# A decoder layer on one core: P V issued for two rows of keys at a time, the end of the cross-attention rearranged, gate and up weights loaded ahead

**Profile.** The page is one execution under the profiler, slowest core; times in us unless marked ns, Lnnn a source line. Parts: engine busy times, 40 slices in busy tenths (PEclk is TensorE's granted clock), DMA queues, the critical chain, the costliest instruction groups (busy, mean ns, idle before and its releaser), DMA issues. The chain is left out here.

```text
span 1417.0 us, 15096 instructions
## 1 busy us (share of the span) xinstructions
PE 1207.2 (85%) x5410; PEld 598.2 (42%) x5410; DVE 858.4 (61%) x1070; ACT 624.1 (44%) x1050; POOL 695.3 (49%) x383
## 2 busy tenths in 40 slices
PE   5988897757889999999999999998546888888875
PEld 2433343324534454444444454442213554554553
DVE  0768587862756556765566656661127767776762
ACT  0243233221355555465545545465023556555544
POOL 1010011100368688776667887778305556555652
PEclk8999898977899999999999999999668999999997
DMA  9465153404120113011030111000050000000000
GB/s 327 133 271 171 67 193 98 153 22 120 36 92 24 46 35 94 18 28 38 21 93 23 46 35 34 5 20 1 0 182 0 9 16 8 16 16 15 8 15 23
DMA packets 43736, 90.53 MB, mean 64 GB/s; under 512 B 6328, under 2 KB 22588, under 8 KB 43088
## 3 DMA queue, kind: packets, MB, share of 16 engines
q1 hardware_dynamic: 33904, 53.88, 13.0%
q0 software_dynamic: 6048, 32.25, 6.2%
q10 hardware_dynamic: 3712, 3.48, 0.7%
HBM read 59.15 MB, written 12.47 MB: 51 GB/s over the span
## 5 line engine op out<-in xcount | busy, mean ns | idle before, releaser
L936 DVE TENSOR_REDUCE c_mx<-c_ps_mx 128x1 f32<-128x1024 f32 x256 | 305.3, 1213 | 175.9 <-PE c_ps_mx L857 174.3
L762 ACT ACTIVATE c_probs<-c_ps_s 128x512 f32<-128x512 f32 x512 | 294.8, 599 | 258.4 <-PE c_ps_s L868 241.2
L711 POOL TENSOR_TENSOR c_acc<-c_acc,c_probs 128x1024 f32<-128x1024 f32 x160 | 375.2, 2383 | 9.6 <-ACT c_probs L762 9.0
L868 PE MATMUL c_ps_s<-c_q,c_k 128*128 128x512 f32 x512 | 272.3, 553 | 26.9 <-ACT c_probs L762 17.7
L278 PE MATMUL a_ps_qkv<-a_w_qkv,a_xT 128*128 128x512 f32 x384 | 177.7, 624 | 16.1 <-DMA a_xT<-in_xT_t 8.1
L868 PEld LDWEIGHTS c_ps_s<-c_q,c_k 128*128 128x128 f32 x512 | 94.2, 190 | 201.7 <-ACT c_probs L762 136.2
L857 PE MATMUL c_ps_mx<-c_k,c_q 101*128 101x512 f32 x512 | 168.2, 410 | 11.0 <-DMA c_q<-c_q_lo 9.4
L711 POOL TENSOR_TENSOR c_acc<-c_probs 128x1024 f32<-128x1024 f32 x32 | 75.4, 2379 | 203.1 <-PE c_ps_job L835 144.7
L881 PE MATMUL c_ps_pv<-c_probs,c_v 128*32 128x512 f32 x1024 | 138.4, 613 | 1.8 <-ACT c_probs L762 1.8
L278 PEld LDWEIGHTS a_ps_qkv<-a_w_qkv,a_xT 128*128 128x128 f32 x384 | 76.8, 202 | 113.1 <-issue 95.3
L857 PEld LDWEIGHTS c_ps_mx<-c_k,c_q 101*128 101x128 f32 x512 | 96.6, 194 | 49.6 <-issue 17.8
(11 more groups left out here) (155 smaller groups left out, 1734.8 us busy)
## 6 DMA issues: line engine op xcount, KB each, us to landing
a_w_raw<-in_w_ffn POOLq DMA_DIRECT2D x32, 768.0 KB, 6.2
ctxT<-in_ctxT SPq DMA_DIRECT2D x4, 2048.0 KB, 9.4
c_q<-c_q_hi SPq DMA_DIRECT2D x128, 64.0 KB
w_quantized<-a_w_ints POOLq DMA_DIRECT2D x18, 384.0 KB, 2.8
c_k<-c_k_hi SPq DMA_DIRECT2D x32, 128.0 KB
c_q<-c_q_lo SPq DMA_DIRECT2D x64, 64.0 KB
out<-f_res SPq DMA_DIRECT2D x16, 256.0 KB, 2.0
a_w_qkv<-in_w_qkv SPq DMA_DIRECT2D x3, 1024.0 KB, 11.6
```

Of the source, the lines that this page charges most:

```text
L711: nc.gpsimd.tensor_tensor(to, old, pair_tile(n), ALU.add).then_inc(summed, 1)
L762: nc.scalar.activation(exp_tile(n), ps_s[n % 2][:], ACT.Exp).then_inc(exp_done, 1)
L868: nc.tensor.matmul(ps_s[n % 2][:], k[:, g, kt * P:(kt + 1) * P], q[:, g, j, :], start=True, stop=True).then_inc(s_done, 1)
L936: nc.vector.tensor_reduce(out=mx[:, i % 2, m:m + 1], in_=ps_mx[m % 2][:], axis=AX.X, op=ALU.max).then_inc(mx_taken, 1)
```

**Starting point.**

| what | value |
| --- | --- |
| runs | 1417.66 us median of 3 (1413.38 to 1418.14) |
| the profiled execution | 1418.76 us, its span 1417.0 us |
| mean granted TensorE clock, of full speed | 0.939 |
| TensorE busy in the span | 1207.2 us (85%) |
| VectorE, ScalarE, GpSimd busy | 858.4, 624.1, 695.3 us |
| 742 to 780 us, one period | TensorE 36.96, VectorE 23.70, ScalarE 21.02, GpSimd 27.82 us busy of 38.00, clock 1.00 |
| 971 to 1008 us, the last period | TensorE 25.59, VectorE 3.38, ScalarE 14.94, GpSimd 29.09 us busy of 37.00, clock 0.78 |
| 1025 to 1060 us, into the feed-forward | TensorE 14.76 us busy of 35.00, clock 0.67 |
| one GpSimd addition of exponentials (L711) | 2383 ns, 192 of them |
| one exponential (L762) | 599 ns, 512 of them |
| one third of a reciprocal (L943) | 1213 ns, 48 of them |

**Task.**

```python
# x: (4, 512, 512); ctx: (4, 1024, 512); 16 query heads of 32, 4 key heads (groups)
x = layernorm(x + self_attention(x))

Q = (x @ Wq).reshape(b, 512, 4, 4, 32) / sqrt(32)
K = (ctx @ Wk).reshape(b, 1024, 4, 32)
V = (ctx @ Wv).reshape(b, 1024, 4, 32)
scores = einsum('bqghd,bkgd->bghqk', Q, K) + m * (k - q)      # slopes by head, then the mask
w = softmax(scores)
x = layernorm(x + einsum('bghqk,bkgd->bqghd', w, V) @ Wo)

gate, up = bitlinear(x, w_gate), bitlinear(x, w_up)           # 512 -> 2048
x = layernorm(x + h_bitlinear(silu(gate) * up, w_down))       # Hadamard, then 2048 -> 512
```

**Change tried.** P V of a period is issued after slots 1, 9, 17 and 25, two rows of keys each time, in place of one row after each of eight slots; both halves of the denominator's matmuls stand in slot 6. In the last period GpSimd sums rows 1 to 4 only and TensorE adds rows 5 to 7; the output projection of groups 0 to 2 of the last batch is issued inside the last period into banks of the maxima; the denominator is inverted and applied tile by tile by VectorE straight from PSUM, and the layer norm goes by tile. The gate and up weights go into buffers that outlive the cross-attention: gate over the context after its last use, up over `xT` after the last query projection. The residual is added in place in `x_sb`.

```diff
 def cross_period(i):
-        put(("den", i - 1), 6, 7)
+        put(("den", i - 1), 6, 6)
...
+    if i == GROUPS - 1:
+        for t in range(NT):
+            for piece, s in enumerate((2 + t, 10 + t, 22 + t)):
+                at[s].append((("out", b, t), piece))
...
 # cross_attention, SyncE
+            sp.wait_ge(job_done, JOB["V", B - 1, 1] + 1)
+            sp.dma_start(gate_weights(ctxT)..., w_quantized[:, :, 0, :]...).then_inc(w_ffn_in[0], 16)
+            sp.wait_ge(job_done, JOB["Q", GROUPS - 1] + 1)
+            sp.dma_start(up_weights(up_later)..., w_quantized[:, :, 1, :]...).then_inc(w_ffn_in[1], 16)
+            for m in range(2):
+                sp.wait_ge(w_ffn_in[m], 16)
...
 # GpSimd
-                for kt in range(1, KVT - 1):
+                for kt in range(1, KVT - 1 if i < GROUPS - 1 else LAST_SUMMED):   # LAST_SUMMED = 5
...
-            normalise(GROUPS - 1)
-            spread(B - 1)
+            for t in range(NT):
+                spread_last(t)
...
 # ScalarE
-                    if s == 2 and i:
+                    if s == 3 and i:
                         take_context(i - 1)
...
-            take_context(GROUPS - 1)
-            evict(("den", GROUPS - 1))
             for t in range(NT):
                 norm(B - 1, t)
...
 # TensorE, denominator
-                        for j in range(HPG):
-                            i = nc.tensor.matmul(..., exp_tile(SLOTS * (of + 1) - HPG + j), start=False, stop=True)
+                        for kt in range(KVT - 1 if of < GROUPS - 1 else LAST_SUMMED, KVT):
+                            for j in range(HPG):
+                                i = nc.tensor.matmul(..., exp_tile(SLOTS * of + HPG * kt + j), start=False, stop=kt == KVT - 1)
...
 # TensorE, P V
-                    if s % HPG == 1:
-                        if s > HPG:
-                            values(i, s // HPG - 1)
-                        elif i:
-                            values(i - 1, KVT - 1)
+                    if s % (2 * HPG) == 1:
+                        for n in range(2):
+                            if s > HPG:
+                                values(i, s // HPG - 2 + n)
+                            elif i:
+                                values(i - 1, KVT - 2 + n)
...
 # VectorE, at the end
-            for piece in range(3):
-                invert(GROUPS - 1, piece)
+            for t in range(NT):
+                cut = slice(t * P, (t + 1) * P)
+                nc.vector.reciprocal(rden[:, cut], ps_job[:, cut]).then_inc(inverted, 1)
+                dve.wait_ge(inverted, 3 * (GROUPS - 1) + t + 1)
+                nc.vector.tensor_tensor(context(GROUPS - 1)[:, cut], ps_pv[:, cut], rden[:, cut], ALU.mult).then_inc(normalised, 1)
             for t in range(NT):
                 residual(("out", B - 1, t))
...
 # feed_forward, SyncE: of the three loads of weights only w_down is left
-            for m in range(3):
-                sp.dma_start(w_sb[m][:]..., w_quantized[:, :, m, :]...).then_inc(w_in[m], 16)
+            sp.dma_start(w_down_sb[:]..., w_quantized[:, :, 2, :]...).then_inc(w_down_in, 16)
```

More of the change, by code:

```diff
@@ L42, with self_attention @@
 MASKED = -2.0 ** 100
-def self_attention(nc, A, x_sb, ahead, staged, w_mean, w_quantized):
+def self_attention(nc, A, x_sb, ahead, staged, w_mean, w_quantized, up_later):
     with ExitStack() as ctx:
@@ L66, in self_attention @@
         qkv = sb("qkv", [P, 3, B, D])
-        prod = sb("prod", [P, B, D])
+        prod = up_later[:, 0]
         score = sb("score", [P, B, H])
@@ L73, in self_attention @@
         rden = sb("rden", [P, H])
-        cx = sb("cx", [P, B, D])
+        cx = up_later[:, 1]
         cxT = sb("cxT", [P, B, KT, P])
@@ L498, in cross_period, with cross_attention @@
     return at
-def cross_attention(nc, A, x_sb, ahead, staged):
+def cross_attention(nc, A, x_sb, ahead, staged, up_later, w_quantized, w_ffn_in):
     with ExitStack() as ctx:
@@ L512, in cross_attention @@
         ones = sb("ones", [P, DH])
-        xT = sb("xT", [P, KT, S])
-        y = sb("y", [P, NT, D])
+        xT = up_later[:, 0]
         q_hi = sb("q_hi", [P, 2, S], F32R)
@@ L578, in cross_attention @@
         ADDS = 2 * (KVT - 2)
+        LAST_SUMMED = 5
         STACK_IN = 16 * (3 * HPG + 3 + 1)
@@ L587, in bank @@
             if job[0] == "out" and job[1] == B - 1:
-                return (ps_job[:], ps_mx[0][:, 0:S])[job[2] % 2]
+                return ps_mx[job[2] // 2][:, job[2] % 2 * S:(job[2] % 2 + 1) * S]
             return ps_job[:]
@@ L596, in before_in_bank @@
             if job[0] == "out" and job[1] == B - 1:
-                return names[n - 2] if job[2] > 1 else names[n - 1] if job[2] == 0 else None
+                return None
             return names[n - 1]
@@ L666, in _ @@
                     sp.dma_start(ctxT[:], A["ctxT"][b + 1].rearrange("(k p) s -> p k s", p=P)).then_inc(ctx_in, 16)
+            sp.wait_ge(job_done, JOB["V", B - 1, 1] + 1)
+            sp.dma_start(gate_weights(ctxT).rearrange("p (c n) -> p c n", n=W_CHUNK),
+                         w_quantized[:, :, 0, :].rearrange("c p n -> p c n")).then_inc(w_ffn_in[0], 16)
+            sp.wait_ge(job_done, JOB["Q", GROUPS - 1] + 1)
+            sp.dma_start(up_weights(up_later).rearrange("p (c n) -> p c n", n=W_CHUNK),
+                         w_quantized[:, :, 1, :].rearrange("c p n -> p c n")).then_inc(w_ffn_in[1], 16)
+            for m in range(2):
+                sp.wait_ge(w_ffn_in[m], 16)
         @block.gpsimd
@@ L688, in spread, with spread_last @@
                 nc.gpsimd.tensor_tensor(shift[:], shift[:], minus_one[:], ALU.mult).then_inc(rstd_step, 1)
+            def spread_last(t):
+                pool.wait_ge(moments_ready, NT * (B - 1) + t + 1)
+                if t == 0:
+                    pool.wait_ge(x_ready, NT * (B - 1))
+                c, before = slice(t, t + 1), 4 * (B - 1) + 4 * t
+                nc.gpsimd.tensor_tensor(var[:, c], moments[:, t, 1:2], eps[:, c], ALU.add).then_inc(rstd_step, 1)
+                pool.wait_ge(rstd_step, before + 1)
+                nc.gpsimd.tensor_tensor(rstd[:, c], var[:, c], minus_half[:, c], ALU.pow).then_inc(rstd_step, 1)
+                pool.wait_ge(rstd_step, before + 2)
+                nc.gpsimd.tensor_tensor(shift[:, c], moments[:, t, 0:1], rstd[:, c], ALU.mult).then_inc(rstd_step, 1)
+                pool.wait_ge(rstd_step, before + 3)
+                nc.gpsimd.tensor_tensor(shift[:, c], shift[:, c], minus_one[:, c], ALU.mult).then_inc(rstd_step, 1)
             def normalise(i):
@@ L768, in norm @@
             def norm(b, t):
-                act.wait_ge(rstd_step, 4 * (b + 1))
-                nc.scalar.activation(x_sb[:, t * B + b, :], y[:, t, :], ACT.Identity, bias=shift[:, t:t + 1],
+                act.wait_ge(rstd_step, 4 * (b + 1) if b < B - 1 else 4 * (b + t + 1))
+                nc.scalar.activation(x_sb[:, t * B + b, :], x_sb[:, t * B + b, :], ACT.Identity, bias=shift[:, t:t + 1],
                                      scale=rstd[:, t:t + 1]).then_inc(x_ready, 1)
@@ L828, in work @@
                     if piece == 0:
-                        pe.wait_ge(summed, ADDS * (of + 1))
+                        pe.wait_ge(summed, ADDS * (of + 1) if of < GROUPS - 1 else ADDS * of + 2 * (LAST_SUMMED - 1))
                         for j in range(HPG):
@@ L833, in work @@
                         pe.wait_ge(exp_done, SLOTS * (of + 1))
-                        for j in range(HPG):
-                            i = nc.tensor.matmul(to[DH * j:DH * j + DH, :], ones[:], exp_tile(SLOTS * (of + 1) - HPG + j),
-                                                 start=False, stop=True)
+                        for kt in range(KVT - 1 if of < GROUPS - 1 else LAST_SUMMED, KVT):
+                            for j in range(HPG):
+                                i = nc.tensor.matmul(to[DH * j:DH * j + DH, :], ones[:], exp_tile(SLOTS * of + HPG * kt + j),
+                                                     start=False, stop=kt == KVT - 1)
                 elif kind == "out":
                     _, b, t = job
-                    if piece == 0:
-                        pe.wait_ge(normalised, G * (b + 1))
+                    if b < B - 1:
+                        if piece == 0:
+                            pe.wait_ge(normalised, G * (b + 1))
+                    else:
+                        if piece == 0:
+                            pe.wait_ge(mx_taken, UNITS * GROUPS)
+                        pe.wait_ge(normalised, G * b + piece + 1 + (t if piece == G - 1 else 0))
                     if b == 0 and t == 0 and piece == 0:
@@ L901, in _ @@
                                 maxima(i + 1, m)
-                    if s % HPG == 1:
-                        if s > HPG:
-                            values(i, s // HPG - 1)
-                        elif i:
-                            values(i - 1, KVT - 1)
+                    if s % (2 * HPG) == 1:
[4 more added lines that the diff above has]
```

(62 more changed lines are left out.)

**Forecast.** TensorE was taken to set the pace inside a period, 36.96 of 38.00 us busy, and the cross-attention's end to be a chain. Savings of 8 + 17.5 + 9 = 34.5 us off 1417.66 gave 1383 us, range 1368 to 1398.

**Outcome.** Run time stayed within half a per cent, up by 0.34%.

The changed kernel takes 1419.96 us (median of 20 runs, 1417.08 to 1426.96) against 1415.92 us before (20 runs): ratio 1.0034, interval 1.0022 to 1.0045. It is slower by a third of a per cent where 2.4% faster was forecast. The profiled execution took 1418.98 us, its span 1417.2 us.

A forecast was written before the change was run, and what follows sets the result against it.

The forecast's parts named there:

- The end of the cross-attention: Last period through last norms: four GpSimd additions spared, norms finishing at about 1019.5 instead of 1037.28, saving 17.5 us.
- The weights loaded ahead: Feed-forward's first up projection: with both weights there, it starts about 7 us behind the norms rather than 16, saving 9 us.
- The periods: Cross-attention periods: P V gives about 0.2 us a period, the joined denominator 0.3; 8 us taken over 15 periods.
- the price of the pairs: P V in each period: four shape changes saved at 0.16 to 0.36 us, less 0.84; about 0.2 us gained.
- The row that moved out of the gap: The block after slot 29, in TensorE's wait for transposed maxima, moves to the next period's slot 1, costing 0.84 us.
- The joined denominator: Denominator matmuls within each period, joined: saves 0.3 us a period.
- The way to slower that I named: Longer P V blocks starve ScalarE: 60 double blocks each cost 0.84 us again, 50 us, giving 1441 us; slower: chance 0.03.

**Why the forecast of 1383 us was wrong.**

**The end of the cross-attention: right.** I forecast 17.5 us less, from four additions spared on GpSimd, a denominator finished by TensorE, and reciprocal, residual and norm by tile. The last period with its end went from 74.5 to 54.7 us, 19.8 less. The steps fit too: from the end of the denominator to the last norm's end I took 15 us, and 29.1 became 13.3. What the sum did not have is that the granted clock of the last period with its end rose from 0.77 to 0.95; no run tells what share of the gain that is.

**The weights loaded ahead: right.** I forecast 9 us less ahead of the first up projection. From the last norm to the first product of gate and up, 18.1 us became 8.3, 9.8 less.

**The periods: wrong, by 37 us.** I forecast 8 us less over 15 periods, from fewer changes of the array's shape and the joined denominator; they took 28.6 us more (591.6 to 620.2). With P V back in single rows and all else as changed, the kernel took 1391.23 us and its periods 596.0. The pairing is the main cause: it costs 28.7 us of the median, more than the 24.8 us that all the other parts gain (1416.02 to 1391.23).

The step that failed is the price of the pairs: a gain of 0.2 us a period, made of four changes of shape saved at 0.16 to 0.36 us each, less 0.84 us for the one row of keys that moves out of the gap at a period's end. Over 15 periods that is 3 us of gain; measured were 24.2 us of loss (596.0 to 620.2). Three more kernels divide this loss, each read from one profiled execution:

- **The three pairs that stay outside the gap: 4.0 us lost** (596.0 us with single rows, 600.0 with these pairs alone), where the middle of my range gives 12 us of gain. A pair saves 0.14 us (1.86 against 2 x 1.00), and TensorE's busy time did fall by 6.3 us. But TensorE then waited 10.4 us more: for exponentials 17.4 in place of 11.4 us, for VectorE to take maxima 3.3 in place of 0.2, for the low part of the keys 1.4 in place of nothing. I had read a busy share of 36.96 in 38.00 us as TensorE setting the pace, so that each saved instruction would shorten the period; the waits show that it did not.
- **The row that moved out of the gap: 9.9 us lost** (600.0 to 609.9, with the last pair as well and with matmuls of no use in the gap that hold the clock up; their own cost is in it). The first four slots of the periods took 13.6 us more, the gaps 4.0 less. I had 8.7 us for this (15 times 0.84 less the middle of a change saved), so this term was right.
- **The clock: 10.3 us lost** (609.9 to 620.2, without those matmuls). I took the full clock for granted and put this at nothing. With the row gone, TensorE worked 3.15 us of a 5.00 us gap instead of 4.03. Behind six gaps in a row, and one later, the granted clock fell to its lower level, 1.2 GHz; the first four slots of such a period took 6.20 us, at a mean of 0.72 of the full clock, instead of 4.60. Four matmuls of no use put into each of 15 gaps kept the clock up behind every gap from the second one on to the loads of weights, and the kernel took 1407.87 us, 12.1 less than without them.

The Trainium skill, "TensorE: Matmul & The Clock Gate", section "HAM oscillation — how this bites in real kernels", describes a loop whose waits throttle TensorE anew in every turn, so that each turn starts at the low clock. Here seven periods of the changed kernel start so, and five more behind like gaps stay at the full clock. Its example is one long wait for data; here the longest single wait in the gap shown is 0.86 us.

**The joined denominator gave less than its share.** I took 0.3 us a period. The 13 periods ahead of the loads of weights took 515.1 us with single rows and all else as changed, against 516.7 before: 0.12 us a period, with the other small changes to the slots in it.

**A collision that I left out.** The gate and up weights are loaded while the transposed maxima of the last period but one travel, which made their score wait 4.43 us, with the clock low behind it. Loaded later, the periods took 5.5 us less, with a kernel time of 1412.76 us. Single rows and later loads together were not run.

**The way to slower that I named** was ScalarE starved by long blocks, each second row costing its 0.84 us again, at 50 us in all. For the 45 pairs outside the gap that would be 38 us, and they lost 4.0: the direction came true, and this mechanism is at most a small part of it.

One correction: a period is 40.3 us long before and 42.2 after (mean over 13, from first score to first score), not 38. And one thing stays open: gaps that look alike were followed by a fall of the clock or not. 3.15 us of work in 5.00 were, before 662.3 us, and 3.17 in 5.00 were not, before 742.8; nor were four more of the changed kernel. The Trainium skill, "TensorE: Matmul & The Clock Gate", section "What's actually happening", says that the chip watches activity by a rhythm of its own which doesn't start with the kernel; no run here shows whether that decides it.

**What to carry to other kernels.**

Work that sits in a gap where the engine waits anyway is nearly free (here a row of 1.00 us lengthened seven of fifteen gaps by 0.4 us and five others by less than 0.1), and outside the gap it costs its length (0.80 us more in the period's first four slots); ask of each block that is merged with another where it stood. Busy time saved counts only if the engine does not wait longer instead: 6.3 us saved by pairs came with 10.4 us of waits. Work in a gap can also hold up TensorE's clock: when a change takes it out, compare the granted clock behind the gap in both traces before crediting the saved instructions. Price each part of a bundle by itself, since here one part cost 28.7 us and hid a kernel of 1391 us.

**What was not expected of the hardware.**

- The clock can fall without any long wait: waits of 0.26, 0.86 and 0.77 us within 5.00 us (3.15 us of work) were followed by 0.72 of the full clock. It need not: 3.17 us of work in 5.00 were followed by 1.00 in the same execution. With 3.90 us of work in 5.10, by the added matmuls, or 4.03 in 5.00, by the row put back, none of the gaps from the second one on to the loads of weights was followed by a fall.
- More work made the kernel faster: 15 times four matmuls, 12.1 us less.
- Loads of 2 MB each on SyncE's queue held up small transfers on ScalarE's queue: the score that needs them came 6.22 us after the second small one's issue (950.38 to 956.60), against 1.95 us in a period without such loads (784.34 to 786.29).
